# Residual tiles of their own, a convolution of three sums on even and odd tokens, and the second pass normalised beside h2

### What is the reference?

```python
xn = layernorm(x)                                   # [2, 8192, 1024]
# attention-like branch, I = 2048
h, gate = split(xn @ in_proj_w.T); gate = silu(gate)
conv = causal_conv1d(h, conv_w, taps=4, groups=8) + conv_b   # a chunk of 128 channels reads two chunks
h = conv * gate
m = silu(layernorm(h) @ fc_w.T) @ cproj_w.T
a = (m + h) @ out_w.T
# ffn branch, 4096 wide, ternary weights with a scale per row
f = silu(xn @ w1.T) * (xn @ w2.T)
f = gelu(f @ h1.T); f = gelu(f @ h2.T)
out = x + a + f @ w3.T
```

### What does the change do?

- The residual rows of w3: blocks 21 and 12 of the last two units of a pass get tiles of their own, loaded ahead; before, one tile per unit parity took all four blocks in turn.
- The convolution: a pass's tokens are split into even and odd ones, and two outputs next to each other are made of three sums of four matmuls (a sum that both need, with added weights; one for each of the two, with differences of tokens) instead of two of eight. VectorE makes the added weights and the token differences, ScalarE evicts the shared sum.
- The begin: the halo tile comes after the eight others, fewer tiles are scaled by ScalarE, and two of the token sums are made by quarters.
- The second pass's tiles are loaded, normalised, transposed and stored one by one beside h1 and h2 of the first pass.

```diff
     return n % PER
+def y_slot(n, b):
+    if UNITS[n][2] < 2 or b in ("11", "22"):
+        return n % 2
+    return n % 2 + (2 if b == "21" else 4)
...
-    def conv(p, c, t):
-        fill("conv", p, c, t)
-        put("dve", "ev_conv", p, c, t)
+    def conv(p, c):
+        def shared_sum():
+            fill("both", p, c)
+            put("act", "ev_both", p, c)
+        def odd_tokens():
+            fill("odd", p, c)
+            put("dve", "ev_odd", p, c)
+        def even_tokens():
+            fill("even", p, c)
+            assert FILLERS[("even", (p, c))] == FILLERS[("both", (p, c))] + 2
+            put("dve", "ev_even", p, c)
+        return [shared_sum, odd_tokens, even_tokens]
     def total(p, t):
         fill("sum", p, t)
...
             if s in ahead:
                 ahead[s]()
             evictions(n, x)
+            if s < 2 and 0 < i < 9:
+                put("dve", "cd", p, 2 * i - 2 + s)
+            if s >= 12 and i < 8:
+                put("dve", "cw", p, 2 * i + s - 12)
             while late:
                 late.pop(0)()
             if s in after:
...
-        if 1 <= i <= 5:
+        if 2 <= i <= 5:
             turn_tile(i - 1)
     put("dve", "apply", 8)
-    for n in (0, 1):
-        sums(n, "S13")
-        sums(n, "S2")
+    def first_sums():
+        sums(0, "S13")
+        sums(0, "S2")
+        for q in (2, 3):
+            put("dve", "tq", "T1", q)
+            put("dve", "tq", "T2", q)
+        sums(1, "S13")
+        sums(1, "S2")
+    for q in (0, 1):
+        put("dve", "tq", "T1", q)
+        put("dve", "tq", "T2", q)
+    def between_products(k):
+        if k < 160:
+            c, s = divmod(k, 5)
+            if s == 0:
+                put("pool", "ld_prep", c)
+            if s == 2:
+                put("dve", "prep", c)
+                put("sp", "st_prep", c)
+            return
+        i, s = divmod(k - 160, 8)
+        i += 9
+        if s == 0:
+            put("sp", "ld_x", i)
+        if s == 2:
+            put("dve", "stat", i)
+            put("act", "rs", i)
+        if s == 3:
+            put("dve", "apply", i)
+        if s == 4:
+            turn_tile(i)
+            put("sp", "st_xn1", i)
     def rest_of_sums():
         put("dve", "tx", 0, "T3")
         put("dve", "tx", 0, "T4")
         for n in (0, 1):
             sums(n, "S4")
+        put("dve", "apply", 0)
+        turn_tile(0)
     for p in range(NP):
         for i in range(9):
             F = []
             if i > 0:
-                F += [(lambda c=2 * (i - 1) + r, t=t: conv(p, c, t)) for r in range(2) for t in range(2)]
+                F += conv(p, 2 * i - 2) + conv(p, 2 * i - 1)
             if p == 0 and 0 < i < 8:
                 F.insert(0, lambda i=i: halo(i))
             after, ahead = {}, {}
             if p == 0 and i == 0:
-                ahead = {s: (lambda j=5 + s: turn_tile(j)) for s in range(4)}
-                after[3] = lambda: (put("dve", "tx", 0, "T1"), put("dve", "tx", 0, "T2"))
+                ahead = {s: (lambda j=5 + s: turn_tile(j)) for s in range(2)}
+                ahead[2] = lambda: (turn_tile(7), turn_tile(8), first_sums())
                 after[5] = rest_of_sums
                 after[9] = lambda: halo(0)
-            if p == 0 and i in (1, 2):
-                after = {s: (lambda j=4 * i + 5 + (s - 3) // 3: put("dve", "stat", j)) for s in (3, 6, 9, 12)}
-            if p == 0 and i == 2:
-                after[13] = lambda: put("act", "rs8")
-            if p == 0 and 3 <= i < 7:
-                j = 3 + 2 * i
-                after = {0: lambda j=j: put("dve", "apply", j), 1: lambda j=j: put("dve", "apply", j + 1)}
-                F.insert(2, lambda j=j: turn_tile(j))
-                F.insert(4, lambda j=j: turn_tile(j + 1))
-            if p == 0 and i == 7:
-                F.insert(0, lambda: put("sp", "st_xn1"))
             pair(p, i, F, after, ahead)
         ld_fc(p, 0)
...
-                    c, at_c = divmod(7 * (m + 16 * (layer == "h2")) + PRODUCTS.index(x), 6)
-                    if p == 0 and c < 32 and at_c == 0:
-                        put("pool", "ld_prep", c)
-                    if p == 0 and c < 32 and at_c == 3:
-                        put("dve", "prep", c)
-                        put("sp", "st_prep", c)
+                    turn_no = 7 * (m + 16 * (layer == "h2")) + PRODUCTS.index(x)
+                    if p == 0:
+                        between_products(turn_no)
                     if x == "B21":
...
                 if turns_over and s == 1:
                     put("act", "ld_xn1")
                 evictions(u, x)
+                if i == 1 and s == 5:
+                    for b in ("21", "12"):
+                        put("sp", "ld_y", n, b)
+                        put("sp", "ld_y", n + 1, b)
                 if i == 1 and x == "B11":
                     sums(u, "S3")
                 if x == "T1":
...
     def hg(p, c, c0, n):
         return big(HOME[p]["tA" if c < 8 else "tB"], (c % 8) * T + c0, n)
-    def hr(p, c, c0, n):
-        return big(HOME[p]["tC"], (c % 4) * (T + KTAP) + c0, n)
+    def hr(p, c, t, c0, n):
+        return big(HOME[p]["tC"], ((c % 4) * 2 + t) * HW + c0, n)
+    def hr_ends(p, c, c0):
+        return big(HOME[p]["tC"], (c % 4) * 2 * HW, 2 * HW).rearrange("p (t n) -> p t n", t=2)[:, :, c0:c0 + 2]
+    def saved(c):
+        return hsv[:, c * KTAP:(c + 1) * KTAP].rearrange("p (t n) -> p t n", t=2)
+    def hd(p, c, t, c0, n):
+        k = c % 4
+        off = 8 * HW + 2 * k * HW if k < 3 else 4096
+        return big(HOME[p]["tC" if k < 3 else "o0"], off + t * HW + c0, n)
+    def convs(p, c):
+        return big(HOME[p]["o1"], 4096 + (c % 4) * 512, 512)
+    def both(p, c):
+        return fbig(HOME[p]["o1"], 6144 + (c % 2) * 1024, NT)
     def u_t(p, m, t):
         return big(HOME[p]["tC"], m * T + t * NT, NT)
...
+    def tokens(src, p, tc):
+        r = p * T + (tc % 4) * 256
+        return src[r:r + 256, :].rearrange("(n two) c -> n two c", two=2)[:, tc // 4, :]
     def prep_buf(j, k):
...
     def s3b(p, half):
         return wsl(S3B[p], half * 1024, 1024).bitcast(F32)
-    def y_t(n):
-        return wsl(YT[UNITS[n][1]], (n % 2) * 1024, 1024).bitcast(F32)
+    def y_t(n, b):
+        k = y_slot(n, b)
+        if k < 2:
+            return wsl(YT[UNITS[n][1]], k * 1024, 1024).bitcast(F32)
...
-                elif kind == "conv":
-                    p, c, t = key
+                elif kind == "both":
+                    p, c = key
                     g = c // 2
                     n = UNIT[("ih", p, g)]
-                    pe.wait_ge(*at("ld_conv", p, c))
+                    pe.wait_ge(*at("cw", p, c))
                     pe.wait_ge(*at("c21", n))
                     pe.wait_ge(*at("f12", n))
                     if p == 0:
                         pe.wait_ge(*at("ev_halo", g))
                     else:
                         pe.wait_ge(*at("halo1", g))
-                    bank = fbank("conv", *key)
-                    for j in range(2 * KTAP):
-                        ic, k = divmod(j, KTAP)
-                        ins = pe.matmul(bank, convw(p, c)[:, j * 128:(j + 1) * 128],
-                                        hr(p, 2 * g + ic, t * NT + 1 + k, NT), start=j == 0, stop=j == 2 * KTAP - 1)
-                    ins.then_inc(sem["conv"], 1)
+                    for j in range(4):
+                        ic, k = divmod(j, 2)
+                        ins = pe.matmul(fbank("both", *key), convs(p, c)[:, j * 128:(j + 1) * 128],
+                                        hr(p, 2 * g + ic, 0, 1 + k, NT), start=j == 0, stop=j == 3,
+                                        skip_group_check=True)
+                    ins.then_inc(sem["both"], 1)
+                elif kind in ("odd", "even"):
+                    p, c = key
+                    g = c // 2
+                    t = int(kind == "odd")
+                    pe.wait_ge(*at("cd", p, 2 * g + 1))
+                    for j in range(4):
+                        ic, k = divmod(j, 2)
+                        w = ic * KTAP + 2 * k + t
+                        ins = pe.matmul(fbank(kind, *key), convw(p, c)[:, w * 128:(w + 1) * 128],
+                                        hd(p, 2 * g + ic, t, k, NT), start=j == 0 and t == 1, stop=j == 3,
+                                        skip_group_check=True)
+                    ins.then_inc(sem[kind], 1)
                 elif kind == "sum":
                     p, t = key
                     if p == 0 and t == 0:
...
                     n = key[0]
                     act.wait_ge(*at("mm", n, "B22"))
                     leave(n, "12", bank_a(n)).then_inc(sem["f12"], 1)
+                elif kind == "ev_both":
+                    p, c = key
+                    act.wait_ge(*at("both", p, c))
+                    if c >= 2:
+                        act.wait_ge(*at("ev_odd", p, c - 2))
+                    elif p == 1:
```

(131 more changed lines are left out.)

132 lines of the change are left out of this document (68 added, 64 removed).

### What does the profiler show before the change?

The page is one execution under the profiler, slowest core; times in us unless marked ns, Lnnn a source line. Parts: engine busy times, 40 slices in busy tenths (PEclk is TensorE's granted clock), DMA queues, the critical chain, the costliest instruction groups (busy, mean ns, idle before and its releaser), DMA issues.

```text
span 2890.2 us, 38401 instructions; the slowest of 8 cores (2881.7 to 2890.2 us)
## 1 busy us (share of the span) xinstructions
PE 2821.0 (98%) x13320; PEld 1278.6 (44%) x13320; DVE 1324.0 (46%) x1959; ACT 708.2 (25%) x1128; POOL 300.4 (10%) x534
## 2 busy tenths in 40 slices
PE   6999999999999999999979999999999999999999
PEld 2444444444444444444434444444444444444444
DVE  6656755653333533333455576647322234222225
ACT  4436221321111111111023443213211111111110
POOL 1110020011111111110011000200000000000000
PEclk9999999999999999999999999999999999999999
DMA  8555384487777777865654534844555555555573
GB/s 184 84 97 85 68 135 116 94 134 118 127 121 122 110 127 120 125 103 154 206 113 77 93 68 84 130 124 96 94 88 88 88 88 83 87 87 87 88 235 107
DMA packets 137034, 320.52 MB, mean 111 GB/s; under 512 B 11504, under 2 KB 56688, under 8 KB 134800
## 3 DMA queue, kind: packets, MB, share of 16 engines
q0 software_dynamic: 88608, 226.59, 49.7%
q1 hardware_dynamic: 48096, 89.38, 9.5%
q10 hardware_dynamic: 144, 2.10, 0.2%
HBM read 511.03 MB, written 33.55 MB: 188 GB/s over the span
## 4 chain that ended last, share of the span: by engine, by line
PE 91%; DMA 3%; DVEq 2%; DVE 2%; issue 1%; ACT 1%; SPq 0%; ACTq 0%; POOLq 0%
PE ps L853 75%; PE ps L893 4%; PE ps L947 4%; PE ps L936 4%; PE ps L926 4%; DMA out<-wr 1%; DVE ab L1215 1%; DVEq L1213 1%; DMA ab<-x 1%; DMA wr<-scr 1%; ACT ab L1059 0%; PE ps L910 0%; PE ps L903 0%; DMA ab<-fcT 0%; DVEq L1105 0%
## 5 line engine op out<-in xcount | busy, mean ns | idle before, releaser
L853 PE MATMUL ps<-ab,wr 128*128 128x512 bf16 x10368 | 2288.3, 380 | 37.8 <-DVE wr L1267 14.6
L853 PEld LDWEIGHTS ps<-ab,wr 128*128 128x128 bf16 x10368 | 1011.9, 98 | 1266.9 <-issue 62.4
L957 ACT ACTIVATE ef<-ps 128x512 f32<-128x512 f32 x504 | 297.1, 595 | 882.1 <-PE ps L853 871.4
L1228 DVE TENSOR_TENSOR ef<-ps,ef 128x512 f32<-128x512 f32 x152 | 104.1, 690 | 579.6 <-PE ps L853 570.8
L972 ACT ACTIVATE ab<-ef,params_s 128x512 bf16<-128x512 f32 x192 | 138.6, 722 | 644.1 <-DVE ef L1233 240.0
L1233 DVE TENSOR_TENSOR ef<-ps,ef 128x512 f32<-128x512 f32 x152 | 104.4, 688 | 206.0 <-PE ps L853 202.8
L1099 DVE TENSOR_TENSOR wr<-wr 128x2048 bf16<-128x2048 bf16 x64 | 78.4, 1225 | 253.5 <-PE ps L853 253.2
L1440 POOL DMA_DIRECT2D wr<-h2T x128 | 68.3, 534 | 631.3 <-PE ps L853 594.6
L1440 POOL DMA_DIRECT2D wr<-h1T x128 | 68.4, 534 | 609.5 <-PE ps L853 569.7
L1106 DVE TENSOR_TENSOR wr<-wr 128x512 bf16<-128x512 bf16 (+1 forms) x160 | 119.2, 745 | 15.3 <-issue 0.7
L1102 DVE TENSOR_TENSOR wr<-wr 128x512 bf16<-128x512 bf16 (+1 forms) x160 | 119.2, 745 | 14.8
(11 more groups left out here) (87 smaller groups left out, 1269.4 us busy)
## 6 DMA issues: line engine op xcount, KB each, us to landing
wr<-h1T POOLq DMA_DIRECT2D x128, 512.0 KB, 6.0
wr<-h2T POOLq DMA_DIRECT2D x128, 512.0 KB, 6.1
wr<-w12T POOLq DMA_DIRECT2D x64, 512.0 KB, 7.6
ab<-w3t SPq DMA_DIRECT2D x14, 2048.0 KB, 23.9
wr<-inprojT POOLq DMA_DIRECT2D x32, 512.0 KB, 7.9
ab<-x SPq DMA_DIRECT2D x32, 512.0 KB, 10.7
w3t<-ef SPq DMA_DIRECT2D x32, 448.0 KB, 4.6
ab<-convP POOLq DMA_DIRECT2D x32, 256.0 KB, 9.6
```

Source lines behind the costliest of these rows:

```text
L853: ins = pe.matmul(bank, stationary(n, x, k), moving(n, x, k), start=x in OPENS and k == 0, stop=k == K - 1, skip_group_check=True)
L957: return act.activation(out, src, AF.Copy, bias=0.0, scale=1.0)
```

### What were the times without the change?

| stretch or whole | number |
|---|---|
| profiled execution | 2892.03 us, its span 2890.2 us on the slowest core |
| TensorE busy | 2821.0 us, 13320 matmuls |
| VectorE busy | 1324.0 us |
| ScalarE busy | 708.2 us |
| 30 to 60 us: TensorE busy, granted clock | 24.74 of 30 us, 0.89 |
| 110 to 250 us: TensorE, VectorE busy | 139.63 and 84.31 of 140 us |
| 1450 to 1500 us: TensorE busy, granted clock | 34.67 of 50 us, 0.86 |
| 2860 us to the end: TensorE busy | 25.10 of 31 us |

### Faster or slower?

The kernel now needs 0.73% less time.

The changed kernel takes 2871.0 us (2870.87 and 2871.15) against 2892.35 us before: the ratio is 0.9927 with a 95% interval of 0.9911 to 0.9944, about 21 us less. It is faster, but by half of the 40 us that were forecast, and just over the upper bound of 2870 us.

What follows compares the result with a forecast made beforehand. TensorE was taken to bound the kernel; 27.6 (convolution) + 16 (turn) + 1 (end) + 4 (begin) - 9 (VectorE's pressure) gave about 40 us less, so 2852 us, range 2838 to 2870.

Steps and rivals of the forecast that it cites:

- TensorE sets the time, and the convolution is worth 27.6 us: Whole kernel and convolution: TensorE, busy 98% of the span, bounds it; 128 fewer matmuls at 0.216 us save 27.6 us.
- The wait at the turn ends, about 16 us: Turn between passes: own buffers end TensorE's 14.6 us residual-addition wait and keep the clock at 1.00, together some 16 us.
- The end, about 1 us: Kernel's end: the same store-and-load chain hides behind the last product but for about 1 us, counted as gained.
- The begin gives back 4 us: Kernel's begin: the third product's 4.29 us wait for token sums shrinks, giving back 2 to 5 us, taken as 4.
- the sums by quarters: Kernel's begin: token sums by quarters, with the 32-row tile put last, should give back 2 to 5 us.
- VectorE's pressure costs 9 us: Beside the convolution: VectorE rises from 60% to 91% busy, its evictions come late, and TensorE's waits cost 9 us, both passes.
- The tiles beside h2 cost TensorE nothing: Beside h2: moving the eight tiles there leaves TensorE's work as it is, and VectorE has room.

### Why the prediction missed its range

**The main cause.** Forecast were 2852 us (2838 to 2870), 40 us less; measured were 2871.0 us, 21 us less. The change makes the kernel faster because the convolution needs 128 matmuls less, and because TensorE no longer waits up to 14.6 us at the turn of the passes. It gains no more, above all because cproj has two weight buffers instead of three, which cost 12 us, a term that the forecast did not have. The second loss is a begin that comes 7.3 us later in the mean of the cores, where 4 us were forecast as gained. With three weight buffers for cproj the kernel took 12 us less than changed, 2856.7 us; with the old begin alone, 4 us less, 2866.0 us; with both, 2855.8 us; with token rows loaded in order as well, 2851.3 us in one run. With the convolution alone put back it took 24 us more than changed; with the one residual tile for all four blocks put back, 9.6 us more.

That the kernel with its losses undone comes near the forecast 2852 us is in part luck: the 4 us of the begin never came, and the 9 us that were taken off for VectorE's pressure were about 3.

**TensorE sets the time, and the convolution is worth 27.6 us: right.** Groups of four start 0.86 us before what follows, 0.216 us a matmul, as was read from groups of eight, and 128 of them are 27.6 us. By the run with the old convolution the kernel's time fell by 24 us from it, since some waits come with it.

**The wait at the turn ends, about 16 us: right.** Between the last w3 group of the first pass and the first convolution of the second the slowest core gained 15.1 us. The wait of 14.6 us became 0.55 us, and matmuls there run at full clock (granted 1.00 from 1450 to 1500 us, 0.86 before). But the term was read on one core, and the kernel's time is a maximum over cores: this stretch took 35.0 to 39.5 us by core before the change and 24.5 us after it, a gain of 10.4 to 15.1 us. An estimate from each core's span before, less its own gain, leaves 14 us for the kernel. Putting the shared tile back cost it 9.6 us.

**The end, about 1 us: right.** Behind TensorE's last product the slowest core needed 5.1 us before (2885.1 to 2890.2) and 4.1 us after (2865.2 to 2869.3). From the last output product to the end the kernel gained 2.8 us; what gave the rest was not tried apart.

**The begin gives back 4 us: wrong in sign.** It lost 8.2 us on the slowest core up to the first halo product (the first 128x4 products), 7.3 us in the mean of all cores. Three things were overlooked, and none of them is in the sums by quarters that were weighed. The first two were put back only together, with the whole sums, which brought the halo product 3.9 us forward in the mean:
- The first weight tiles are asked for at 13.4 us instead of 2.2 us, and TensorE waits 6.5 us for them with the tokens ready. The first product starts at 30.70 instead of 27.93 us, the third at 42.13 instead of 40.05.
- The 32-row tile, put last, is normalised by VectorE only after all other sums, while TensorE stands before its transposes for 3.71 us. It stops the third product in two: 8 matmuls before it took 3.24 us, 16 behind it 6.39 us, 0.40 each instead of 0.216, with a granted clock of 0.59 from 42.0 to 45.5 us and 0.56 from 49 to 56 us, near the 1.2 GHz level. Before the change the same 24 matmuls ran without a stop in 7.64 us. There too the clock was low at first (0.68 from 40 to 47.5 us, behind a wait of 4.29 us), but it was 1.00 from 47.5 us on. So the slower clock costs 2.0 us more than before. The Trainium skill, "TensorE: Matmul & The Clock Gate" (what's actually happening), says that the lower level is the default and activity releases it. The trace agrees: TensorE ran from 49.09 us on without a wait, and from 56 us on the clock was 1.00.
- Loads of every second row land later. With the old begin put back the first halo product still came at 50.6 us in the mean; with rows in order as well it came at 47.5, as before the change.

And the quarters gave nothing: the last one ended 2.8 us after the last tile's eviction (41.99 against 39.14), as the two whole sums had done before (40.0 against 37.2). Of the 2.8 us, 0.9 are weight sums that stand before the last quarters.

**VectorE's pressure costs 9 us: mis-sized.** It was 2.0 us in the second pass (11.8 gained between first and last convolution instead of 13.8) and next to nothing, net, in the first; the run with the old convolution gives about 3 us for both. The forecast put VectorE at 60% busy beside the convolution before and 91% after. Its estimate of a chunk's work, 3.7 us, was near (3.39 measured). The base was wrong: 60% came from the first pass, where the tiles of the second were still being normalised, and the change takes these away. Beside the second pass's convolution VectorE was 51% busy before and 75% after, not 91%.

**Not in the sum: the weight buffers, 12 us lost.** This is the largest loss, and the forecast put it at nothing without a reason. The change gives fc three buffers and cproj two (`"ld_cp": lambda p, m: m % 3` became `m % 2`), without a word on it in the change's name, and in lines that the shortened diff leaves out. The trace before shows the room: the cproj loads took 7.1 us in the median and 15.8 at most from issue to landing, and TensorE never waited for one. With one buffer less a load is asked for a whole chunk later, and on the slowest core four loads came late, by up to 3.8 us each:

```profile
387.92 1.89 PE L1048 MATMUL ps<-ab 128*128 128x512 bf16 x8 [3.15 <-DMA ab<-cprojT]
417.81 3.57 PE L1048 MATMUL ps<-ab 128*128 128x512 bf16 x8 [3.83 <-DMA ab<-cprojT]
421.17 1.91 PE L953 MATMUL ps<-ab,wr 128*128 128x512 bf16 x4
422.88 2.34 PE L1048 MATMUL ps<-ab 128*128 128x512 bf16 x8
...
1804.23 1.89 PE L1048 MATMUL ps<-ab 128*128 128x512 bf16 x8 [2.91 <-DMA ab<-cprojT]
```

The waits are not all of it. Of the 11.2 us that the first pass lost from its first cproj product to its first output product, 7.9 are the waits. Behind the longest one the granted clock was 0.53 from 420 to 424 us, and the next 20 matmuls took 7.25 us (417.81 to 425.06) instead of 4.3: another 2.9 us.

The third buffer of fc gave 2.3 us in return; TensorE had waited 1.7 us for fc weights before.

**The tiles beside h2 cost TensorE nothing: right.** The tiles' eight groups of transposes, 0.45 us each from their start to that of what follows, left the first pass's convolution stretch: 17.3 us were gained there, 13.8 of them the convolution's, 3.6 the tiles', less 0.1. They came back before the turn, where 5.3 us were lost: TensorE was busy 4.0 us more (984.9 against 980.9), and the rest are short waits that no run takes apart.

The sum on the slowest cores: 27.6 for the convolution, 15.1 at the turn, 2.8 at the end and 2.3 for fc are gained; 8.2 at the begin, 2.1 beside the convolution, 11.2 and 3.6 on the way to the output product of the first pass and to the last one of the second, and 1.7 in the stretch of h1 and h2 are lost. 21.0 us are left, and the spans differ by 20.9.

### What carries over to other kernels?

Read a large diff for the sizes that it changes in passing: a buffer count that goes from three to two is a term of its own, and the loads' longest time to landing, set against the time from one use of a buffer to the next, says whether it will wait. At a begin that waits for loads, follow each tile from its issue to its first use in the new order, since what is asked for later or read in another pattern lands later. Take the base load of an engine from a stretch that will still look the same after the change.

### What did the runs show of the hardware?

- Loads of 512 KB tiles from every second row of 4 KB took 17.5 to 20.0 us to land (median of a core) in the queue of nine at the old begin, from rows in order 15.8 to 16.6 us, with the same bytes and the same row length, in one execution of each on all 8 cores. The Trainium skill, "DMA: Bandwidth & Descriptors" (latency and other measured facts), lists rates that fall with the row pitch from 512 KiB on; no run here has such pitches, and why 8 KB instead of 4 KB is slower stays open.
- A bf16 subtraction with operands that start at an odd element kept its pace: 513 columns took 0.427 us, 512 columns with even starts 0.417, an f32 operand 0.69. The Trainium skill, "VectorE: DVE Perf Modes" (the perf-mode tier table), puts two-operand operations on bf16 in SBUF at twice the rate of those with f32 or PSUM operands. The trace agrees in the order, 0.42 against 0.69; at 512 columns the ratio is 1.6.
- A wait of TensorE can cost more than its length. Behind the 3.83 us wait for cproj weights the granted clock fell to 0.53 from 420 to 424 us, near the 1.2 GHz level, and 20 matmuls took 2.9 us longer than at 1.00.
